# Cross-attention block: maxima matmuls in pairs before pairs of score halves, in place of one and one by turns

## The chip, the cores and the metric

One core of a Trainium2 chip runs the whole program. The metric is the device time of one execution in microseconds (us). The time before is 858.79 us, the median of three runs (858.15 to 860.26).

## What is computed

A transformer block in float32 on 32 batches of 56 query rows and 1500 context rows, 128 wide. The cross-attention has 16 heads of 8. Of the feed-forward's 16 experts the gates leave expert 1 alone.

```python
q = layernorm(x) @ Wq + bq;  k = ctx @ Wk + bk;  v = ctx @ Wv + bv   # split into 16 heads
scores = einsum('bhqd,bhkd->bhqk', q, k) / sqrt(8)
x = x + softmax(scores) @ v (heads merged) @ Wo + bo
x = x + relu(layernorm(x) @ W1[1] + b1[1]) @ W2[1] + b2[1]
```

## The kernel before

Each engine has its program written out by hand, in `block.tensor`, `block.scalar` and so on, with semaphores between them. All work of the attention goes through a loop of steps, one for each batch `b` (`steps`, L205, and `step`, L491 for TensorE, L649 for ScalarE, L825 for VectorE). A step is software-pipelined over three batches: it takes the scores, exponentials and attends of batch `b`, the maxima of batch `b+1` (a pass of scores whose only use is the row maximum that is subtracted later), and the transposes and the key projections of batch `b+2`, with the value projections of `b+1`. With the two steps ahead of the first batch there are 34 steps.

A step has four slots (0 to 3). In a slot TensorE issues six halves of scores (`score`, L444: half `n` is two matmuls of 224 columns into one of the two banks `S_BANK`, for eight heads of one tile of 125 keys), one block of three attends (`attend`, L460: 48 small matmuls), and between them the products of that slot (L401 transposes, L410 keys, L420 values). Into this it weaves the 24 maxima matmuls of the step (`score_max`, L424, L432: 500 columns each, into three banks `X_BANK` in turn). In slot 3 the sums of the batch before are turned (L479) and their inverses spread (L487), and `shift_rows` (L440) turns the shift that the 24 maxima gave.

Where a maxima matmul goes is set by the table `MX_COUNTS`: a row for each slot, a column for each place of `MX_PLACES`. A number in that tuple is the half ahead of which the maxima come; "sums" is ahead of the sums in slot 3, "attend" just ahead of the attends, "early" and "late" ahead of and behind products.

What each waits for:

- a half of scores waits for the exponential of the half two before it, which had its bank (`exped`, L453);
- a maxima matmul waits for the reduce of the one three before it (`max_reduced`, L431);
- ScalarE takes its work in the order of TensorE's: an exponential for each half (`exponent`, L618, L623), copies of the transposes (L638) and of the values (L632), the upper part of the keys (L646);
- VectorE reduces each maxima matmul (`reduce_max`, L797, L799), stores the lower part of the keys (L822), inverts the sums (`invert_sums`, L781: L783, L785) and, after the step's last reduce, splits the shift into three parts in a chain of six small instructions (`split_shift`, L802: L805 to L817). `shift_rows` on TensorE waits for the last of them. The place of `invert_sums` among the reduces is counted from the same table (L836);
- GpSimd and the sync engine's queue pack queries and keys for later steps.

Of the kernel before, what the change touches and what calls it, by code (L numbers as in the profile page):

```python
# [42 lines left out]
def xattn_ffn_kernel(nc, x, ctx, Wk, bk, Wv, bv, Wq, bq, Wo, bo, W1, b1, W2, b2, out):  # L43
# [38 lines left out]


    MX_PLACES = (1, "sums", "attend", 2, 3, "early", 4, 5, "late")
    MX_COUNTS = ((0, 0, 0, 1, 1, 1, 1, 1, 1), (1, 0, 1, 1, 1, 0, 1, 1, 1), (1, 0, 1, 1, 1, 1, 1, 1, 0),
                 (1, 1, 1, 1, 0, 0, 0, 0, 0))
    MX_FIRST = [sum(sum(c) for c in MX_COUNTS[:s]) for s in range(SLOTS + 1)]
    assert MX_FIRST[-1] == MX
    K_LO_AT = {(1, 5): 0, (2, 0): 1, (2, 5): 2}
# [3 lines left out]
    with ExitStack() as es:  # L93
# [102 lines left out]
        def inside(b, d=0):  # L196

            return not isinstance(b.n, int) or 0 <= b.n + d < B
# [146 lines left out]
        def _(pe):  # L345
# [78 lines left out]
            def score_max(b1_, n):  # L424
                c, p = n // PAIRS, n % PAIRS
                if c == 0 and p % 2 == 0:
                    pe.wait_ge(q_packed[p // 2], 16 * PACKS * (b1_.n + 1))
                if c in (0, 2) and p % 2 == 0:
                    pe.wait_ge(k_packed[c // 2][p // 2], 16 * PACKS * (b1_.n + 1))
                if n >= len(X_BANK):  # L430
                    pe.wait_ge(max_reduced, MX * b1_.n + n - len(X_BANK) + 1)  # L431
                mm(ps[0:PC, X_BANK[n % len(X_BANK)], 0:UC], q_mx[:, b1_.par, p // 2, PC * (p % 2):PC * (p % 2) + PC],  # L432
                   k_pack[0:3 * R, b1_.par, p // 2, UC * c:UC * c + UC],
                   start=True, stop=True).then_inc(max_scored, 1)
# [56 lines left out]
            def step(b, in_first=lambda: None):  # L491
                bm, b1_, b2_ = b.plus(-1), b.plus(1), b.plus(2)

                def maxima(slot, place):
                    if inside(b, 1):
                        at = MX_PLACES.index(place)
                        first = MX_FIRST[slot] + sum(MX_COUNTS[slot][:at])
                        for n in range(first, first + MX_COUNTS[slot][at]):
                            score_max(b1_, n)
# [222 lines left out]
        def _(dve):  # L722
# [58 lines left out]
            def invert_sums(bm):  # L781
                dve.wait_ge(sums_turned, bm.n + 1)
                vec.reciprocal(inv_sum[:].rearrange("p i j -> p (i j)"), ps[0:PC, B_BANK, 0:PAIRS]).then_inc(sums_inverted, 1)  # L783
                dve.wait_ge(sums_inverted, 2 * bm.n + 1)
                vec.tensor_tensor(inv_mask[:], inv_sum[:].rearrange("p i (j o) -> p i j o", o=1).broadcast_to([PC, 2, G, R]),  # L785
                                  block_mask[:].rearrange("p i (o r) -> p i o r", o=1).broadcast_to([PC, 2, G, R]),
                                  ALU.mult).then_inc(sums_inverted, 1)
# [37 lines left out]
            def step(b, in_first=lambda: None):  # L825
                bm, b1_, b2_ = b.plus(-1), b.plus(1), b.plus(2)
                for slot in range(SLOTS):
                    if slot == 0 and inside(b, -1):
                        store_acc(bm)
                    for n in range(MX_FIRST[slot], MX_FIRST[slot + 1]):  # L830
                        at = slot, n - MX_FIRST[slot]
                        if at in K_LO_AT and inside(b, 2):
                            store_k_lo(b2_, K_LO_AT[at])
                            if K_LO_AT[at] == 1:
                                in_first()
                        if at == (LAST, sum(MX_COUNTS[LAST][:3])) and inside(b, -1):  # L836
                            invert_sums(bm)
# [80 lines left out]
```

## Time and profile before

| | |
|---|---|
| median of three runs | 858.79 us (858.15 to 860.26) |
| the profiled execution, its own time | 858.04 us |
| its span in the profile | 856.0 us |
| TensorE matmuls busy | 827.1 us, 97% |
| VectorE busy | 681.3 us, 80% |
| ScalarE busy | 553.5 us, 65% |
| GpSimd busy | 267.3 us, 31% |
| granted TensorE clock, mean | 0.994 of full speed |

The span runs from the first to the last instruction that the profile shows; the execution's time has some 2 us around it. Matmuls are pipelined, so their recorded times overlap: what a group of matmuls takes is read from its start to the start of the next group in the timeline. A line of the timeline merges neighbours of one kind, and its duration then runs from the start of the first to the end of the last. PEld is TensorE's weight load, which can run beside the matmul ahead of it.

### The profile page before, as it was taken

Reading aid. Unit: us, or ns where it says so; the run is one execution under the profiler, and the core shown is the slowest. Engines: PE = TensorE matmul, PEld = TensorE weight load, DVE = VectorE, ACT = ScalarE, POOL = GpSimd, SP = SyncE. Lnnn points to the kernel's source line nnn. Section 1 sums busy time; section 2 is a strip of 40 time slices with the busy share of each in tenths; the row PEclk is TensorE's granted clock in tenths of the full one; section 3 lists DMA queues with packets and bytes.
Section 4 is the critical chain, followed back from the end, with each engine's and each line's share of the span. In section 5 each row is a group of like instructions: output and inputs, shape, how many; then the busy total and the mean of one; then the engine's idle time right before and its main releaser. Section 6 shows DMA issues by size and latency. Waiting matters only on the chain.

```text
span 856.0 us, 29927 instructions
## 1 busy us (share of the span) xinstructions
PE 827.1 (97%) x10448; PEld 682.6 (80%) x10448; DVE 681.3 (80%) x1354; ACT 553.5 (65%) x1116; POOL 267.3 (31%) x506
## 2 busy tenths in 40 slices
PE   3789999999999999999999999999999999999988
PEld 2368888888888888888888888888888888888875
DVE  4777888888888888888888878788888878888855
ACT  2456666667676667676666676666667676766663
POOL 6733222333322223333222333332223333222000
PEclk9999999999999999999999999999999999999999
DMA  4665555545555554565555445555554465554101
GB/s 139 165 161 135 138 142 138 142 129 151 141 140 138 141 136 130 136 150 138 142 135 145 131 129 148 141 143 137 139 141 128 130 152 141 143 134 107 34 3 44
DMA packets 58719, 112.11 MB, mean 131 GB/s; under 512 B 19490, under 2 KB 42404, under 8 KB 58692
## 3 DMA queue, kind: packets, MB, share of 16 engines
q1 hardware_dynamic: 46404, 100.72, 46.0%
q0 software_dynamic: 12288, 11.03, 5.2%
q8 instruction: 17, 0.28, 0.1%
q14 instruction: 10, 0.08, 0.0%
HBM read 26.02 MB, written 0.92 MB: 31 GB/s over the span
## 4 chain that ended last, share of the span: by engine, by line
PE 94%; DVE 3%; DMA 1%; ACT 1%; issue 0%; SPq 0%
PE ps L432 23%; PE ps L455 20%; PE ps L470 19%; PE ps L420 10%; PE ps L410 9%; PE ps L401 5%; PE ps L440 2%; DVE mx L799 2%; PE ps L487 2%; DMA ctx_rows<-in_ctx_dram 1%; PE ps L479 1%; PE ps L568 1%; PE ps L576 1%; DVE xn L742 1%; PE ps L361 0%; PE ps L382 0%
## 5 line engine op out<-in xcount | busy, mean ns | idle before, releaser
L799 DVE TENSOR_REDUCE mx<-ps 112x1 f32<-112x500 f32 x768 | 474.9, 671 | 47.7 <-PE ps L432 42.2
L623 ACT ACTIVATE probs<-ps 125x448 f32<-125x448 f32 x768 | 378.8, 550 | 193.9 <-PE ps L455 192.7
L432 PE MATMUL ps<-k_pack,q_mx 96*112 96x500 f32 x768 | 356.7, 466 | 3.3 <-DVE mx L799 2.1
L455 PEld LDWEIGHTS ps<-q_pack,k_pack 128*125 128x125 f32 x1536 | 264.4, 188 | 48.0 <-ACT probs L623 24.8
L455 PE MATMUL ps<-q_pack,k_pack 128*125 128x224 f32 x1536 | 286.6, 279 | 1.7 <-ACT probs L623 1.7
L332 POOL DMA_DIRECT2D q_mx<-q_diag x384 | 189.8, 502 | 30.0 <-POOL q_diag L318 22.4
L313 POOL CAST q_pack<-q_mx 96x896 fp32r<-96x896 f32 x32 | 29.7, 927 | 485.8 <-PE ps L455 477.4
L432 PEld LDWEIGHTS ps<-k_pack,q_mx 96*112 96x112 f32 x768 | 135.8, 177 | 53.1 <-DVE mx L799 31.0
L470 PE MATMUL ps<-probs,v_ext 125*32 125x112 f32 (+1 forms) x6144 | 173.7, 261 | 0.0
L470 PEld LDWEIGHTS ps<-probs,v_ext 125*32 125x32 f32 (+1 forms) x6144 | 141.3, 104 | 26.6 <-issue 22.2
L420 PE MATMUL ps<-wv_sb,ctx_t 128*125 128x128 f32 x768 | 103.5, 278 | 0.0
L410 PE MATMUL ps<-ctx_t,wk_sb 128*128 128x500 f32 x192 | 97.2, 588 | 0.0
L420 PEld LDWEIGHTS ps<-wv_sb,ctx_t 128*125 128x125 f32 x768 | 91.9, 188 | 3.0
L646 ACT ACTIVATE k_hi<-ps,bk_sb 128x500 fp32r<-128x500 f32 x96 | 65.3, 680 | 37.5 <-PE ps L410 37.5
L822 DVE SCALAR_TENSOR_TENSOR k_lo<-ps,bk_sb,k_hi 128x500 fp32r<-128x500 f32 x96 | 70.6, 735 | 19.9 <-ACT k_hi L646 17.9
L632 ACT COPY v_ext<-ps 125x512 f32<-125x512 f32 x96 | 56.4, 587 | 28.3 <-PE ps L420 26.8
L638 ACT COPY ctx_t<-ps 128x500 f32<-128x500 f32 x96 | 53.2, 588 | 16.3 <-PE ps L401 12.7
L401 PE MATMUL ps<-ident,ctx_rows 125*128 125x125 f32 x384 | 52.8, 274 | 7.5 <-DMA ctx_rows<-in_ctx_dram 7.5
L401 PEld LDWEIGHTS ps<-ident,ctx_rows 125*128 125x128 f32 x384 | 44.6, 144 | 10.6 <-issue 8.1
L779 DVE COPY acc_sb<-ps 128x224 f32<-128x224 f32 x32 | 12.6, 392 | 41.7 <-PE ps L470 41.7
L410 PEld LDWEIGHTS ps<-ctx_t,wk_sb 128*128 128x128 f32 x192 | 32.2, 193 | 2.6 <-issue 0.7
L843 DVE CAST q_pack<-ps 32x448 fp32r<-32x448 f32 x32 | 20.1, 629 | 16.6 <-PE ps L440 16.6
(81 smaller groups left out, 362.9 us busy)
## 6 DMA issues: line engine op xcount, KB each, us to landing
k_pack<-k_hi SPq DMA_DIRECT2D x256, 125.0 KB, 2.3
ctx_rows<-in_ctx_dram SPq DMA_DIRECT2D x32, 750.0 KB
k_pack<-k_lo SPq DMA_DIRECT2D x128, 125.0 KB, 2.3
k_pack<-k_hi SPq DMA_DIRECT2D x256, 62.5 KB, 2.0
q_mx<-q_diag POOLq DMA_DIRECT2D x384, 28.0 KB, 2.0
k_pack<-k_lo SPq DMA_DIRECT2D x128, 62.5 KB, 2.1
x_sb<-in_x_dram SPq DMA_DIRECT2D x1, 896.0 KB, 5.4
out_dram<-xn SPq DMA_DIRECT2D x3, 256.0 KB, 2.3
```

The costliest lines, as they stand in the source:

```text
L332: pool.dma_start(q_mx[R * term:R * term + R, b2_.par, g].bitcast(F32), q_diag[R * g:R * g + R, part].rearrange("p i q -> p (i q)").bitcast ...
L401: last = nc.tensor.transpose(ps[:, bank, KP * s:KP * s + KP], ctx_rows[:, b2_.par, UT * u + s], ident[0:KP, 0:KP])
L410: mm(ps[:, K_UNIT[u], 0:UC], wk_sb[:], ctx_t[:, b2_.par, UC * u:UC * u + UC], start=True, stop=True).then_inc(k_projected, 1)
L420: last = mm(ps[0:KP, V_UNIT[u], D * s:D * s + D], ctx_t[:, b1_.par, KP * t:KP * t + KP], wv_sb[:], start=True, stop=True)
L432: mm(ps[0:PC, X_BANK[n % len(X_BANK)], 0:UC], q_mx[:, b1_.par, p // 2, PC * (p % 2):PC * (p % 2) + PC], k_pack[0:3 * R, b1_.par, p // 2, U ...
L455: last = mm(ps[0:KP, S_BANK[half], GC * g:GC * g + GC], k_pack[:, b.par, 2 * half + g, KP * t:KP * t + KP], q_pack[:, b.par, 2 * half + g] ...
L470: last = mm(ps[R * j:R * j + hi - lo, O_BANK, PC * i:PC * i + PC], v_ext[:, b.par, t, j, lo:hi], probs[0:KP, 2 * (t % RING) + j // 2, GC * ...
L623: nc.scalar.activation(probs[0:KP, 2 * (t % RING) + half], ps[0:KP, S_BANK[half], 0:HALF], ACT.Exp, scale=SCALE).then_inc(exped, 1)
L632: copy(dst, src).then_inc(v_stored, 1)
L646: nc.scalar.activation(k_hi[:, UC * u:UC * u + UC], ps[:, K_UNIT[u], 0:UC], ACT.Identity, bias=bk_sb[:]).then_inc(k_hi_stored, 1)
L799: vec.tensor_reduce(mx[:, n % PAIRS, n // PAIRS:n // PAIRS + 1], ps[0:PC, X_BANK[n % len(X_BANK)], 0:UC], AX.X, ALU.max).then_inc(max_redu ...
L822: vec.scalar_tensor_tensor(k_lo[:, cols], ps[:, K_UNIT[u], 0:UC], bk_sb[:], k_hi[:, cols].bitcast(F32), ALU.add, ALU.subtract).then_inc(k_ ...
```

## The change

The table `MX_COUNTS` has other numbers. Each slot still holds as many maxima matmuls as before (6, 7, 7 and 4), so which maxima lie in which slot is the same.

```diff
     MX_PLACES = (1, "sums", "attend", 2, 3, "early", 4, 5, "late")
-    MX_COUNTS = ((0, 0, 0, 1, 1, 1, 1, 1, 1), (1, 0, 1, 1, 1, 0, 1, 1, 1), (1, 0, 1, 1, 1, 1, 1, 1, 0),
-                 (1, 1, 1, 1, 0, 0, 0, 0, 0))
+    MX_COUNTS = ((0, 0, 0, 2, 0, 1, 2, 0, 1), (0, 0, 2, 2, 0, 0, 2, 0, 1), (0, 0, 2, 2, 0, 1, 2, 0, 0),
+                 (0, 2, 0, 2, 0, 0, 0, 0, 0))
```

On TensorE, slot 0 behind its transposes and the start of slot 1, before (L432 is a maxima matmul, each L455 x2 one half of scores, L401 the transposes, L470 the attends):

```order
L401 MATMUL ps<-ident,ctx_rows 128x125 x8
L432 MATMUL ps<-k_pack,q_mx 112x500
L455 MATMUL ps<-q_pack,k_pack 125x224 x2
L432 MATMUL ps<-k_pack,q_mx 112x500
L455 MATMUL ps<-q_pack,k_pack 125x224 x2
L401 MATMUL ps<-ident,ctx_rows 128x125 x4
L432 MATMUL ps<-k_pack,q_mx 112x500
L455 MATMUL ps<-q_pack,k_pack 125x224 x2
L432 MATMUL ps<-k_pack,q_mx 112x500
L455 MATMUL ps<-q_pack,k_pack 125x224 x2
L432 MATMUL ps<-k_pack,q_mx 112x500
L470 MATMUL ps<-probs,v_ext 32x112 x4
```

The same place in the change:

```order
L401 MATMUL ps<-ident,ctx_rows 128x125 x8
L432 MATMUL ps<-k_pack,q_mx 112x500 x2
L455 MATMUL ps<-q_pack,k_pack 125x224 x4
L401 MATMUL ps<-ident,ctx_rows 128x125 x4
L432 MATMUL ps<-k_pack,q_mx 112x500
L455 MATMUL ps<-q_pack,k_pack 125x224 x4
L432 MATMUL ps<-k_pack,q_mx 112x500 x2
L470 MATMUL ps<-probs,v_ext 32x112 x4
```

Half 4 of slot 0 now stands behind two maxima matmuls and not one, and the two halves that open slot 1 follow each other directly.

On TensorE in slot 3, around the sums (L479), before:

```order
L432 MATMUL ps<-k_pack,q_mx 112x500
L479 MATMUL ps<-sum_sel,acc_sb 112x4 x2
L432 MATMUL ps<-k_pack,q_mx 112x500
L470 MATMUL ps<-probs,v_ext 32x112 x4
L470 MATMUL ps<-probs,v_ext 17x112 x4
L470 MATMUL ps<-probs,v_ext 32x112 x4
L470 MATMUL ps<-probs,v_ext 17x112 x4
L470 MATMUL ps<-probs,v_ext 32x112 x4
L470 MATMUL ps<-probs,v_ext 17x112 x4
L432 MATMUL ps<-k_pack,q_mx 112x500
L455 MATMUL ps<-q_pack,k_pack 125x224 x4
```

The same place in the change:

```order
L432 MATMUL ps<-k_pack,q_mx 112x500 x2
L479 MATMUL ps<-sum_sel,acc_sb 112x4 x2
L470 MATMUL ps<-probs,v_ext 32x112 x4
L470 MATMUL ps<-probs,v_ext 17x112 x4
L470 MATMUL ps<-probs,v_ext 32x112 x4
L470 MATMUL ps<-probs,v_ext 17x112 x4
L470 MATMUL ps<-probs,v_ext 32x112 x4
L470 MATMUL ps<-probs,v_ext 17x112 x4
L432 MATMUL ps<-k_pack,q_mx 112x500 x2
L455 MATMUL ps<-q_pack,k_pack 125x224 x4
```

The sums now stand straight ahead of the attends, and the last two maxima of the step, not the last one, stand behind them.

On VectorE in the same slot (L783 and L785 invert the sums; L805 and L809 open the split of the shift), the piece of the difference:

```order
 L799 TENSOR_REDUCE mx<-ps 112x1 x5
 L822 SCALAR_TENSOR_TENSOR k_lo<-ps,bk_sb,k_hi 128x500
-L799 TENSOR_REDUCE mx<-ps 112x1 x5
-L783 RECIPROCAL inv_sum<-ps 112x8
-L785 TENSOR_TENSOR inv_mask<-inv_sum,block_mask 112x256
-L799 TENSOR_REDUCE mx<-ps 112x1
+L799 TENSOR_REDUCE mx<-ps 112x1 x4
+L783 RECIPROCAL inv_sum<-ps 112x8
+L785 TENSOR_TENSOR inv_mask<-inv_sum,block_mask 112x256
+L799 TENSOR_REDUCE mx<-ps 112x1 x2
 L805 TENSOR_REDUCE neg_max<-mx 112x8
 L809 CAST shift<-neg_max 112x8
```

The sums are inverted ahead of the step's last two reduces, not ahead of the last alone.

## Rows read from the trace of the kernel before

**Rows 1.** The page: busy time by engine, and the chain that ended last.

```profile
PE 827.1 (97%) x10448; PEld 682.6 (80%) x10448; DVE 681.3 (80%) x1354; ACT 553.5 (65%) x1116; POOL 267.3 (31%) x506
...
PE 94%; DVE 3%; DMA 1%; ACT 1%; issue 0%; SPq 0%
```

**Rows 2.** The view of waits: who waited for whom, us in total, times, longest.

```profile
PEld ps L455 <- ACT probs L623: 24.8, 95, 0.6
```

**Rows 3.** Timeline of TensorE, slots 0 and 1: start, duration (us), engine, line, tiles, count.

```profile
401.75 0.38 PE L455 MATMUL ps<-q_pack,k_pack 128*125 128x224 f32 x2
401.96 0.39 PE L432 MATMUL ps<-k_pack,q_mx 96*112 96x500 f32 x1
...
403.07 0.38 PE L455 MATMUL ps<-q_pack,k_pack 128*125 128x224 f32 x2
403.28 0.39 PE L432 MATMUL ps<-k_pack,q_mx 96*112 96x500 f32 x1
...
405.33 0.49 PE L432 MATMUL ps<-k_pack,q_mx 96*112 96x500 f32 x1
405.65 0.38 PE L455 MATMUL ps<-q_pack,k_pack 128*125 128x224 f32 x2
```

**Rows 4.** Timeline of TensorE ahead of the first scores.

```profile
32.75 0.93 PE L432 MATMUL ps<-k_pack,q_mx 96*112 96x500 f32 x3 [0.52 <-DVE rows_all L772]
33.52 0.27 PE L401 MATMUL ps<-ident,ctx_rows 125*128 125x125 f32 x1
```

**Rows 5.** Timeline of ScalarE, slots 0 and 1.

```profile
401.37 1.05 ACT L638 COPY ctx_t<-ps 128x500 f32<-128x500 f32 x2
402.31 1.00 ACT L623 ACTIVATE probs<-ps 125x448 f32<-125x448 f32 x2
...
406.15 0.98 ACT L623 ACTIVATE probs<-ps 125x448 f32<-125x448 f32 x2 [1.49 <-PE ps L455]
```

**Rows 6.** Timeline of the weight loads, start of slot 1.

```profile
403.36 0.35 PEld L455 LDWEIGHTS ps<-q_pack,k_pack 128*125 128x125 f32 x2
```

**Rows 7.** Timeline of TensorE, end of slot 2 and slot 3.

```profile
413.75 0.37 PE L455 MATMUL ps<-q_pack,k_pack 128*125 128x224 f32 x2
...
415.20 0.46 PE L455 MATMUL ps<-q_pack,k_pack 128*125 128x224 f32 x2
...
416.17 0.47 PE L479 MATMUL ps<-sum_sel,acc_sb 128*112 128x4 f32 x4
416.49 0.46 PE L432 MATMUL ps<-k_pack,q_mx 96*112 96x500 f32 x1
416.88 1.36 PE L470 MATMUL ps<-probs,v_ext 125*32 125x112 f32 x48
418.17 0.48 PE L432 MATMUL ps<-k_pack,q_mx 96*112 96x500 f32 x1
418.49 0.59 PE L455 MATMUL ps<-q_pack,k_pack 128*125 128x224 f32 x4
418.92 1.04 PE L420 MATMUL ps<-wv_sb,ctx_t 128*125 128x128 f32 x8
...
420.86 0.57 PE L440 MATMUL ps<-ident_bf,shift 112*32 112x112 bf16 x8
```

**Rows 8.** Timeline of ScalarE, end of slot 2.

```profile
414.29 0.97 ACT L623 ACTIVATE probs<-ps 125x448 f32<-125x448 f32 x2
```

**Rows 9.** Timeline of VectorE, slot 3.

```profile
415.08 3.01 DVE L799 TENSOR_REDUCE mx<-ps 112x1 f32<-112x500 f32 x5
418.01 0.20 DVE L783 RECIPROCAL inv_sum<-ps 112x8 f32<-112x8 f32 x1
...
418.69 0.68 DVE L799 TENSOR_REDUCE mx<-ps 112x1 f32<-112x500 f32 x1
...
420.56 0.18 DVE L817 CAST shift<-rest 112x8 bf16<-112x8 f32 x1
```

## The prediction

> **What bounds the kernel.** I read the page first. TensorE is busy for 97% of the span, and the chain that ended last lies on it for 94% [rows 1]. The view of waits asks whether that is work or waiting: the largest entry in which a score's weight load waits for an exponential is 24.8 us in 95 waits, and those are loads, which mostly run beside a matmul [rows 2]. So the matmuls stand end to end, and a change pays or costs in two ways alone: a group takes another time behind another neighbour, or TensorE comes to an instruction before what it waits for is done. Both are read from the timelines of one step (one batch, four slots; of 34, 30 carry all the work that a term needs).
>
> In slots 0 and 1 [rows 3] a half of scores takes 0.21 us to the next start (401.75 to 401.96). A maxima matmul straight after attends pays a weight load that nothing hides: 0.32 (405.33 to 405.65), where maxima in a row take 0.23: three from 32.75 to 33.52 are 0.77, less 0.32 for the first [rows 4]. So **an uncovered load costs 0.09**. ScalarE [rows 5] copies the two transposes from 401.37 to 402.42, and then takes the exponentials of halves 4 and 5 from 402.31 to 403.31. With nothing ahead of it, an exponential starts 0.50 after its scores did (405.65, 406.15). Scores wait for the exponential of the half two before, whose bank they take (the second half of slot 1 for half 5, the last of slot 0): its load starts at 403.36, which is 0.05 after 403.31 [rows 6]. A maxima matmul, from 403.28, still covers that load. That cover is what the change takes away.
>
> **The sum, part by part.** Nothing is added or removed; 768 maxima and 768 halves keep their order within each kind, and every queue issues its DMAs in the order that it had. POOL's queue waits for counts of maxima and of scores, and SP's for POOL; those counts are met some 0.2 us later at most, and what they release is read a step later. Three things move.
>
> *Pairs in place of turns.* Maxima in a row are 0.23 each [rows 4], what one takes before a score, and two halves in a row take 0.43 to the next group (418.49 to 418.92) [rows 7], so 0.21 or 0.22 each as before [rows 3]. I take nothing, with 0.01 a pair either way for the range. The Trainium skill, TensorE: Matmul & The Clock Gate, section Back-to-back issue gap, puts the warm gap at columns over 2.4 GHz and 2.5 ns, so 0.211 for 500 columns. The rows of 0.23 do not reach that; by the rule ten pairs a step would save some 0.15, an estimate, and the result below would be 4.5 us lower.
>
> *Slot 0 into slot 1.* Before, half 4 starts at 401.75, ahead of the second maxima matmul; now it comes behind it, at 401.98. Half 5, the third transpose and the maxima matmul that follow stay where they are. The exponential of half 4 can start at 401.98 + 0.50 = 402.48 and not at 402.31; the copies, done at 402.42, no longer set it. The pair of exponentials takes 1.00 as before and ends at 403.48; 0.05 later, at 403.53, the load of slot 1's second half can go. But that half now follows the first directly and is due at 403.07 + 0.21 = 403.28. It starts 0.25 late, at 403.53, and with its load uncovered takes 0.21 + 0.09, so that the next maxima matmul stands at 403.83 and not at 403.49. **+0.34 a step.** Behind the waiting load the whole of TensorE is queued, so nothing makes it up. It cannot be a gain, since a wait only adds; the least is 0, if the exponentials come sooner than any row shows. The most is 0.46, with half of a maxima matmul's 0.23 on top: the exponential of half 3 also starts later now, and the copies behind it, and so half 4's exponential, may slip.
>
> *Slot 3.* Half 4 of slot 2 moves from 413.75 to 413.98 in the same way [rows 7]; its exponential from 414.29 to 414.48, and the pair, 0.97 long, ends at 415.45 [rows 8]. The load of slot 3's second half goes at 415.50, when that half is due (415.20 and 0.30 for a first half behind values): one uncovered load, +0.09, and the sums (L479) start at 416.26 in place of 416.17. The sums were followed by a maxima matmul 0.32 after their start (416.49), and that one, uncovered, took 0.39 until the attends at 416.88. Now the attends follow the sums. No row shows that neighbour. That maxima matmul took 0.07 more than the 0.32 of one between attends and scores, so I bound the step from sums to attends by 0.32 and 0.39 and take 0.32, the row with the same work ahead. Attends at 416.58; they last 1.29 (416.88 to 418.17); two maxima at 417.87 and 418.19; scores at 418.42, **earlier by 0.07** than 418.49.
>
> But now two maxima, not one, come behind the attends, and VectorE has both to reduce before it can split the shift. A reduce starts 0.20 after TensorE's next group does (418.49, 418.69), and reduces follow each other by 0.585: five take 3.01, the last 0.67 to 0.68 [rows 7, 9]. Before, one reduce was left, at 418.69. Now the first of two starts at 418.39 (the inverse of the sums, moved ahead of both, is done by 418.1: four reduces from 415.08 and 0.68), the second at 418.98: 0.29 later. From there to the end of the split are 2.05 (418.69 to 420.74), then 0.05. So the rows of the shift (L440), which stood at 420.86 with 0.07 to spare, can start at 421.08, while TensorE is there at 420.79. A wait of 0.29 where there was none, **+0.22 a step** against before, the gain of 0.07 and the 0.09 included. Both ends: -0.16 if the chain had slack that the rows do not show and the load cost nothing; +0.29 with the slower step to the attends.
>
> At the start of slot 2 the same two halves stand together, but a projection of keys lies ahead of them, longer than the transposes of slot 0; I take nothing, and 0.09 for the range. Elsewhere the maxima pairs wait for the reduce three back: slots 1 and 2 are 12.1 us (403.07 to 415.20) with 14 reduces, 8.2 us, and VectorE is busy for 80% of the span in all [rows 1]; I cost that at nothing, and what it costs without that slack is a rival below. The first and last steps lack one part or another; both terms have 30 steps.
>
> 30 x (0.34 + 0.22) = 16.8 us. The profiled execution took 858.04: 874.8. The median shown, 858.79, lies 0.75 above it, so **875.6**. By the bounds, 0 - 0.16 and 0.46 + 0.29 a step, it would be 854.0 to 881.3.
>
> **The rivals.** *One of the two waits only.* For: VectorE or ScalarE may run a tenth or two ahead, and each wait is a difference of small numbers. Against: 0.25 and 0.29 are far over the 0.01 that the rows round away. Without the wait for the shift, 0.34 - 0.07 = 0.27 a step, 866.9; without the one for the exponential, 0.22, 865.4.
>
> *Neither, so faster.* The attends behind the sums drop one uncovered neighbour, 0.16 a step with no late load: 858.79 - 4.8 = 854.0. It decides if the exponentials of half 5 end by 403.15 in place of 403.48 and the split of the shift 0.29 sooner. The rows speak against both, as the exponential's start follows its scores and two reduces stand in line. A remainder of the waits that cancels the 0.16 would leave no change.
>
> *The maxima starve.* A pair fills two of three banks at once. If a third matmul waits for one more reduce somewhere in each step, half or all of 0.585 comes on top: 884 to 893. VectorE's 20% without work speaks against it [rows 1].
>
> *Pairs run quicker.* If like neighbours gain even the 0.01 a pair of the range, ten pairs in 30 steps give 3 us: 872.6. The 0.23 of maxima in a row speaks against it. The rule cited above from the Trainium skill's TensorE: Matmul & The Clock Gate (Back-to-back issue gap) is this mechanism at 4.5 us, an estimate.
>
> **How the numbers follow.** Both waits: 0.65, with a range of its own of 870.8 to 879.8 (0.40 to 0.70 a step). One wait 0.13, neither 0.09, cancelled 0.03, starving 0.06, quicker pairs 0.04. The range of 864 to 881 leaves out neither, cancelled and starving, 0.18. A measurement here tells about 0.3% (2.6 us) from no change: faster 0.09; same 0.03; slower 0.65 + 0.13 + 0.06 + 0.04 = 0.88.
>
> **What would show it.** In the timeline after: a gap of about 0.3 between the two halves at the start of slot 1, with the load named as waiting for the exponential; attends directly behind the sums, with L440 idle before it for about 0.3, released by the last cast of the split; steps longer by half a microsecond; the groups' own times unchanged. I am wrong if L440 has no idle time, if the second half of slot 1 starts 0.21 after the first, if maxima in a row take less than 0.22, or if maxima wait for reduces in slots 1 and 2.

## The result, and the profile after

The changed kernel takes 876.17 us, the median of four runs (875.55 to 880.32), against 858.81 us before. The ratio is 1.021 with a 95% interval of 1.0176 to 1.0244: slower, by 17.4 us between the medians. The forecast was 875.6 us, in a range of 864 to 881.

The page after, with busy times and the chain that ended last, as in [rows 1]:

```profile
PE 836.9 (96%) x10448; PEld 679.7 (78%) x10448; DVE 684.2 (78%) x1354; ACT 556.2 (64%) x1116; POOL 267.3 (31%) x506
...
PE 84%; DVE 10%; issue 3%; DMA 1%; ACT 1%; SPq 0%; DVEq 0%
```

Every engine has as many instructions as before, but the span grew from 856.0 to 873.4 us. The granted clock was 0.994 before and 0.996 after, so it is not the clock that made the kernel longer. TensorE's busy time grew by 9.8 us with the same matmuls, so it holds some waiting (which, the second experiment shows). In the chain, VectorE went from 3% to 10% and "issue", time in which an engine waited for nothing that the profile shows, from nothing to 3%: what is new is waiting. In the view of waits the first and the last of these lines grew (who waited for whom, us in total, times, longest):

```profile
PEld ps L440 <- DVE shift L817: 14.9, 32, 1.9
PEld ps L455 <- ACT probs L623: 14.2, 60, 0.6
...
PE ps L440 <- DVE shift L817: 9.2, 32, 1.7
```

Before, the same two were:

```profile
PEld ps L440 <- DVE shift L817: 2.4, 2, 1.9
PE ps L440 <- DVE shift L817: 2.0, 2, 1.7
```

L440 now waits in every step for the last cast of the split. The scores' wait for an exponential has fewer us than before (14.2 against 24.8, the line of [rows 2]), and yet it costs something now and cost next to nothing then, as the timeline shows. Idle time of the loads is no measure, since a load that waits beside a matmul costs nothing.

The timeline shows both places. TensorE after, slot 0 into slot 1 (answers to [rows 3]):

```profile
409.44 0.70 PE L432 MATMUL ps<-k_pack,q_mx 96*112 96x500 f32 x2
409.98 0.60 PE L455 MATMUL ps<-q_pack,k_pack 128*125 128x224 f32 x4
410.42 0.59 PE L401 MATMUL ps<-ident,ctx_rows 125*128 125x125 f32 x4
410.77 0.47 PE L432 MATMUL ps<-k_pack,q_mx 96*112 96x500 f32 x1
411.07 0.91 PE L455 MATMUL ps<-q_pack,k_pack 128*125 128x224 f32 x4
411.82 0.62 PE L432 MATMUL ps<-k_pack,q_mx 96*112 96x500 f32 x2
412.37 1.36 PE L470 MATMUL ps<-probs,v_ext 125*32 125x112 f32 x48
```

And ScalarE beside it (answers to [rows 5]):

```profile
409.37 1.06 ACT L638 COPY ctx_t<-ps 128x500 f32<-128x500 f32 x2
410.47 0.98 ACT L623 ACTIVATE probs<-ps 125x448 f32<-125x448 f32 x2
```

Half 4 starts at 409.98 and its exponential 0.49 later, now after the copies have ended (410.43) instead of running into them. The pair of exponentials ends at 411.45. The two halves that open slot 1 take 0.75 (411.07 to 411.82), where two halves take 0.43 elsewhere [rows 7]: the loss is 0.32. Their weight loads (answers to [rows 6]), those of the first half and then, from another window, those of the second:

```profile
411.07 0.29 PEld L455 LDWEIGHTS ps<-q_pack,k_pack 128*125 128x125 f32 x2 [0.15 <-ACT probs L623]
```

```profile
411.50 0.29 PEld L455 LDWEIGHTS ps<-q_pack,k_pack 128*125 128x125 f32 x2
```

The second half's load goes 0.05 after the exponential of half 5 ends, and 0.43 after the first half began, where 0.21 is usual. So 0.22 of the loss is the late start, and the other 0.10 is the load that no matmul covers. The first half's load, too, now waits for an exponential (that of half 4, which ends at 411.02). That costs nothing more, as the second half waits longer anyway.

TensorE after, slot 3 (answers to [rows 7]):

```profile
424.58 0.47 PE L479 MATMUL ps<-sum_sel,acc_sb 128*112 128x4 f32 x4
424.98 1.36 PE L470 MATMUL ps<-probs,v_ext 125*32 125x112 f32 x48
426.27 0.70 PE L432 MATMUL ps<-k_pack,q_mx 96*112 96x500 f32 x2
426.81 0.60 PE L455 MATMUL ps<-q_pack,k_pack 128*125 128x224 f32 x4
...
428.64 0.60 PE L487 MATMUL ps<-ident,inv_mask 112*128 112x112 f32 x4
429.48 0.57 PE L440 MATMUL ps<-ident_bf,shift 112*32 112x112 bf16 x8 [0.23 <-DVE shift L817]
```

And VectorE beside it (answers to [rows 9]):

```profile
423.41 2.42 DVE L799 TENSOR_REDUCE mx<-ps 112x1 f32<-112x500 f32 x4
425.75 0.20 DVE L783 RECIPROCAL inv_sum<-ps 112x8 f32<-112x8 f32 x1
425.98 0.43 DVE L785 TENSOR_TENSOR inv_mask<-inv_sum,block_mask 112x256 f32<-112x256 f32 x1
426.78 1.26 DVE L799 TENSOR_REDUCE mx<-ps 112x1 f32<-112x500 f32 x2 [0.38 <-PE ps L432]
...
429.24 0.18 DVE L817 CAST shift<-rest 112x8 bf16<-112x8 f32 x1
```

Two reduces stand behind the attends. VectorE was idle for 0.38 ahead of them, so they are late because their matmuls are, and not for VectorE's load. The split ends at 429.42, L440 starts 0.06 after, 0.84 behind the spread (428.64) where it stood 0.53 behind it before.

With group starts on TensorE as marks, a step falls into seven stretches. The table has medians in us over the even steps of the middle of the span (13 steps); odd steps agree within 0.02, but for the stretch from slot 1 to slot 2, which in them is 0.08 shorter before and after alike.

| from, to | before | after | difference |
|---|---|---|---|
| shift (L440) to the attends of slot 0 | 2.00 | 2.00 | 0.00 |
| those to the attends of slot 1 | 5.87 | 6.19 | +0.32 |
| those to the attends of slot 2 | 6.15 | 6.13 | -0.01 |
| those to the sums (L479) | 5.98 | 6.08 | +0.10 |
| sums to the attends of slot 3 | 0.71 | 0.40 | -0.32 |
| those to the spread (L487) | 3.45 | 3.67 | +0.22 |
| spread to shift | 0.53 | 0.83 | +0.30 |
| a step | 24.68 | 25.30 | +0.62 |

From the first L440 to the last the time grew from 761.3 to 780.3 us. Nearly all of what separates these 19.0 us from the span's 17.4 lies in the tail, and is no work of the change (last section).

### The profile page after: what moved, and what is told of

It reads as the page before. It is cut to its first block, busy times and chain, and to the rows that moved or that the text cites. A ratio compares the mean times of both kernels' runs of the same rounds, so it can differ in the third digit from the quotient of the medians.

```text
span 873.4 us, 29927 instructions
## 1 busy us (share of the span) xinstructions
PE 836.9 (96%) x10448; PEld 679.7 (78%) x10448; DVE 684.2 (78%) x1354; ACT 556.2 (64%) x1116; POOL 267.3 (31%) x506
## 4 chain that ended last, share of the span: by engine, by line
PE 84%; DVE 10%; issue 3%; DMA 1%; ACT 1%; SPq 0%; DVEq 0%
PE ps L432 21%; PE ps L470 19%; PE ps L455 18%; PE ps L410 9%; PE ps L420 7%; PE ps L401 5%; DVE mx L799 4%; PE ps L440 2%; DMA ctx_rows<-in_ctx_dram 1%; PE ps L479 1%; DVE shift L809 1%; DVE shift L813 1%; DVE shift L817 1%; PE ps L576 1%; DVE neg_max L805 1%
## 5 line engine op out<-in xcount | busy, mean ns | idle before, releaser
L432 PE MATMUL ps<-k_pack,q_mx 96*112 96x500 f32 x768 | 302.5, 460 | 3.4 <-DVE mx L799 2.3
L455 PEld LDWEIGHTS ps<-q_pack,k_pack 128*125 128x125 f32 x1536 | 224.9, 188 | 42.8 <-ACT probs L623 14.2
L455 PE MATMUL ps<-q_pack,k_pack 128*125 128x224 f32 x1536 | 255.5, 286 | 1.9 <-ACT probs L623 1.9
L432 PEld LDWEIGHTS ps<-k_pack,q_mx 96*112 96x112 f32 x768 | 119.7, 176 | 69.7 <-DVE mx L799 40.4
L470 PE MATMUL ps<-probs,v_ext 125*32 125x112 f32 (+1 forms) x6144 | 173.7, 261 | 0.0
L470 PEld LDWEIGHTS ps<-probs,v_ext 125*32 125x32 f32 (+1 forms) x6144 | 141.3, 104 | 24.2 <-ACT probs L623 11.6
L401 PE MATMUL ps<-ident,ctx_rows 125*128 125x125 f32 x384 | 52.8, 274 | 7.6 <-DMA ctx_rows<-in_ctx_dram 7.6
L401 PEld LDWEIGHTS ps<-ident,ctx_rows 125*128 125x128 f32 x384 | 44.6, 144 | 10.8 <-issue 8.2
```

Source lines behind the costliest of these rows:

```text
L401: last = nc.tensor.transpose(ps[:, bank, KP * s:KP * s + KP], ctx_rows[:, b2_.par, UT * u + s], ident[0:KP, 0:KP])
L455: last = mm(ps[0:KP, S_BANK[half], GC * g:GC * g + GC], k_pack[:, b.par, 2 * half + g, KP * t:KP * t + KP], q_pack[:, b.par, 2 * half + g] ...
L470: last = mm(ps[R * j:R * j + hi - lo, O_BANK, PC * i:PC * i + PC], v_ext[:, b.par, t, j, lo:hi], probs[0:KP, 2 * (t % RING) + j // 2, GC * ...
```

## The experiments

Theory: two waits and no other cost. At the start of slot 1 the exponential of half 5 is late, because half 4 comes later, and a maxima matmul no longer covers the load that waits for it. In slot 3 two reduces and not one stand between the attends and the split. Rival: a pair costs by itself, so the loss follows the number of pairs (ten in a step). Each run below stands beside runs of the kernel before on the same chip; where the comparison is with the changed kernel, 876.17 us is its median above.

**Slot 3 as before.** All else as changed:

```diff
-                 (0, 2, 0, 2, 0, 0, 0, 0, 0))
+                 (1, 1, 1, 1, 0, 0, 0, 0, 0))
```

> The table of the change with the row of slot 3 alone as before (sums, maxima matmul, attends, one maxima matmul behind them); 8 of the 10 pairs of maxima are left. Two waits: the wait for the split of the shift goes, and with it the late second half of slot 3; the wait of 0.33 us a step at the start of slot 1 stays. 30 steps by 0.31 to 0.34 over before: 868 to 869 us. Rival (pairs cost by themselves, alike wherever they stand): 8 tenths of the 17.4 us are left, 872.7 us. In the trace L440 has no idle time by the first, and by the rival the groups of maxima or scores take longer than before.

868.87 us, 1.0113 of before (1.0098 to 1.0129), as the two waits say and not as the rival does. The stretch to the attends of slot 1 is still 6.19; those of slot 3 are those of before (0.71, 3.45, 0.53), and so is the one to the sums (5.98). The chain on its page is that of before again (PE 94%, DVE 3%), though 0.32 a step is still lost: the chain shows the wait for the shift and not the one for the exponential.

**Slot 0 and the start of slot 1 as before.** Slot 3 as changed:

```diff
-    MX_COUNTS = ((0, 0, 0, 2, 0, 1, 2, 0, 1), (0, 0, 2, 2, 0, 0, 2, 0, 1), (0, 0, 2, 2, 0, 1, 2, 0, 0),
+    MX_COUNTS = ((0, 0, 0, 1, 1, 1, 1, 1, 1), (1, 0, 1, 2, 0, 0, 2, 0, 1), (0, 0, 2, 2, 0, 1, 2, 0, 0),
```

> The table of the change with the row of slot 0 as before and the first two maxima of slot 1 by turns again (scores, maxima, scores, maxima, attends), all else as changed; 7 of the 10 pairs are left. Two waits: the exponential of the half before starts at its old time, and a maxima matmul covers the load again, so the wait at the start of slot 1 is gone; that of L440 stays. 30 steps by 0.28 to 0.31 over before: 867 to 868 us. Rival (pairs cost by themselves): 7 tenths of 17.4 us are left, 871 us.

867.89 us, 1.0099 (1.0083 to 1.0116). The stretch to the attends of slot 1 is back at 5.87, and that from spread to shift still has 0.83. TensorE's busy time is 828.3 us, near the 827.1 of before, so most of its growth to 836.9 was the wait for the exponential, which the profile counts as busy.

**Both edits.**

> Both edits at once: slot 0, the start of slot 1 and slot 3 as before, and five pairs left in the rest of slot 1 and in slot 2. Two waits: nothing is left to wait for, 858 to 859.5 us, no different from before. Rival (pairs cost by themselves): half of 17.4 us is left, 867.5 us. If the two waits overlap in their causes, the sum of what the two single edits give back is more or less than what both give.

859.27 us, 1.0007 (0.9997 to 1.0017): no difference from before, with five of the ten pairs still there. That rules the rival out. The single edits gave back 7.3 and 8.3 us, both together 16.9; what is over 15.6 is within the intervals. In the traces, from the first L440 to the last, it is 9.1 and 9.0, and 18.6 for both.

**Slot 3 alone.** The table of before with the last row as changed:

```diff
-                 (1, 1, 1, 1, 0, 0, 0, 0, 0))
+                 (0, 2, 0, 2, 0, 0, 0, 0, 0))
```

> The table of before with the row of slot 3 alone as changed. Two waits: the attends come 0.32 sooner behind the sums, a second maxima matmul behind them costs 0.22, L440 waits 0.30; the late second half of slot 3 stays away, since half 4 of slot 2 is not moved. 30 steps by 0.20 over before: 864 to 865.5 us. Rival (half of the cost of slot 3 came from the rest of the change): under 862 us.

864.6 us, 1.0068 (1.0049 to 1.0087), as expected. The stretch from the attends of slot 2 to the sums is 5.98 as before, not 6.08. It was 5.98 in the first experiment too, where half 4 of slot 2 is as late as in the change but a maxima matmul stands between the two halves that open slot 3. So the 0.10 is paid only where both are there, a late half 4 and no cover; neither alone costs anything in that place.

**Slot 0 alone as before**, which leaves the two halves of slot 1 side by side:

```diff
-    MX_COUNTS = ((0, 0, 0, 2, 0, 1, 2, 0, 1),
+    MX_COUNTS = ((0, 0, 0, 1, 1, 1, 1, 1, 1),
```

> The changed table with the row of slot 0 alone as before: half 4 is no longer late, but no maxima matmul stands between the two halves at the start of slot 1. Two waits: the load goes at its old time, 0.05 behind the exponential of half 5, 0.08 later than the half is due, and is uncovered: 0.16 a step in place of 0.33, so 30 times 0.17 under the changed kernel, 870.5 to 871.5 us. Rival a (the late half 4 is all of it): 866 us. Rival b (the missing cover is all of it): 876 us.

872.26 us, 1.0173 (1.0139 to 1.0207). That is 0.8 us over what was expected, while both rivals are farther off. The interval reaches 876.0, the time of rival b, so the trace decides. The stretch to the attends of slot 1 is 6.06 and not 6.19: of the 0.32, 0.19 is the missing cover alone, and the late half 4 adds 0.13 to it. No run has that half late with the cover kept in slot 1; in slot 3 it then cost nothing. TensorE's timeline has the two halves, two maxima and the attends:

```profile
409.91 0.78 PE L455 MATMUL ps<-q_pack,k_pack 128*125 128x224 f32 x4
410.52 0.62 PE L432 MATMUL ps<-k_pack,q_mx 96*112 96x500 f32 x2
411.07 1.36 PE L470 MATMUL ps<-probs,v_ext 125*32 125x112 f32 x48
```

The halves take 0.61 (409.91 to 410.52), where they took 0.75 in the changed kernel and take 0.43 without a wait.

**A shorter exponential.** The order of the change, TensorE untouched:

```diff
+                cols = GC if n == SU - 2 and inside(b, -1) else HALF
-                nc.scalar.activation(probs[0:KP, 2 * (t % RING) + half], ps[0:KP, S_BANK[half], 0:HALF], ACT.Exp,
+                nc.scalar.activation(probs[0:KP, 2 * (t % RING) + half, 0:cols], ps[0:KP, S_BANK[half], 0:cols], ACT.Exp,
```

> The changed order untouched, but the exponential of half 4 of slot 0 is taken of 224 of its 448 columns, from the second batch on. TensorE's program is the same. Two waits: the exponential of half 5 then starts as soon as its own scores allow, 0.50 after them, some 0.2 us sooner, and the second half of slot 1 waits that much less: 0.33 a step becomes 0.10 to 0.15, so 869 to 871 us. Rival (the order on TensorE itself costs this, not ScalarE's lateness): 876 us, no change. Left out: half of one exponential of a step.

872.25 us, 1.0154 (1.0134 to 1.0174). The time is 1.3 us over what was expected, the stretch is as expected: 6.00, so 0.13 of the 0.32 is left. Here is ScalarE's pair of exponentials with the shorter one first, and then, on TensorE, the two halves that wait for it (lines behind the edit have a number one higher):

```profile
408.54 0.79 ACT L624 ACTIVATE probs<-ps 125x224 f32<-125x224 f32 x2
```

```profile
409.13 0.73 PE L455 MATMUL ps<-q_pack,k_pack 128*125 128x224 f32 x4
```

The pair is 0.79 long and not 0.98, and 0.19 is also what the stretch to the attends lost (6.19 to 6.00). So with TensorE's order unchanged, what ScalarE saved came back in full: the wait is for ScalarE.

**A shorter reduce.** The order of the change again:

```diff
+                cols = UC // 2 if n == MX - 1 else UC
-                vec.tensor_reduce(mx[:, n % PAIRS, n // PAIRS:n // PAIRS + 1], ps[0:PC, X_BANK[n % len(X_BANK)], 0:UC], AX.X,
+                vec.tensor_reduce(mx[:, n % PAIRS, n // PAIRS:n // PAIRS + 1], ps[0:PC, X_BANK[n % len(X_BANK)], 0:cols], AX.X,
```

> The changed order untouched, but the last of the 24 reduces of a step reads 250 of its 500 columns; TensorE's program is the same. Two waits: the split of the shift ends some 0.26 us sooner and L440 waits 0.03 to 0.05 instead of 0.30: 30 times 0.26 under the changed kernel, 868 to 869 us. Rival (L440 is late for another reason, as TensorE's own order or the spread of the inverses): 876 us. Left out: half of the columns of one maximum.

869.7 us, 1.0132 (1.0107 to 1.0158), where 868 to 869 was expected. The pair of reduces is shorter by 0.26, and L440 stands 0.57 to 0.58 behind the spread in place of 0.83 (first VectorE, whose lines have a number one higher, then TensorE):

```profile
423.11 1.00 DVE L800 TENSOR_REDUCE mx<-ps 112x1 f32<-112x500 f32 x2 [0.38 <-PE ps L432]
```

```profile
424.97 0.60 PE L487 MATMUL ps<-ident,inv_mask 112*128 112x112 f32 x4
425.55 0.57 PE L440 MATMUL ps<-ident_bf,shift 112*32 112x112 bf16 x8
```

What VectorE saved, TensorE got back in full, so the wait is for the reduces behind the attends; 0.04 of it is left.

**One maxima matmul fewer in slot 3.** The change has one gain in it: attends straight behind the sums, 0.71 to 0.40. The price was the second reduce. This kernel has the order of before, keeps one maxima matmul behind the attends, and moves one to the end of slot 2:

```diff
-    MX_COUNTS = ((0, 0, 0, 1, 1, 1, 1, 1, 1), (1, 0, 1, 1, 1, 0, 1, 1, 1), (1, 0, 1, 1, 1, 1, 1, 1, 0),
-                 (1, 1, 1, 1, 0, 0, 0, 0, 0))
+    MX_COUNTS = ((0, 0, 0, 1, 1, 1, 1, 1, 1), (1, 0, 1, 1, 1, 0, 1, 1, 1), (1, 0, 1, 1, 1, 1, 1, 1, 1),
+                 (1, 1, 0, 1, 0, 0, 0, 0, 0))
...
-    K_LO_AT = {(1, 5): 0, (2, 0): 1, (2, 5): 2}
+    K_LO_AT = {(1, 5): 0, (2, 0): 1, (2, 6): 2}
```

> The table of before, but one maxima matmul of slot 3 moved to the end of slot 2, behind the values, so that slot 3 has the attends straight behind the sums and still one maxima matmul behind them; the last store of the lower keys on VectorE goes one reduce later, into what was an idle time of 0.55 us. Theory: attends behind sums save 0.09 us a step as in the change, and the chain of the shift now starts no later than before, so nothing is given back: 30 steps by 0.09 under before, 856 us, a ratio of 0.997. Rival (the 0.09 is eaten by the load that is uncovered behind the values, or VectorE is late elsewhere): 858.8 us or more.

854.33 us, 0.9942 of before (0.9928 to 0.9955): faster than both kernels, and 1.7 us under the 856 that was expected. TensorE and VectorE in its slot 3:

```profile
414.92 0.47 PE L479 MATMUL ps<-sum_sel,acc_sb 128*112 128x4 f32 x4
415.32 1.36 PE L470 MATMUL ps<-probs,v_ext 125*32 125x112 f32 x48
416.61 0.48 PE L432 MATMUL ps<-k_pack,q_mx 96*112 96x500 f32 x1
...
418.77 0.60 PE L487 MATMUL ps<-ident,inv_mask 112*128 112x112 f32 x4
419.30 0.57 PE L440 MATMUL ps<-ident_bf,shift 112*32 112x112 bf16 x8
```

```profile
409.38 3.76 DVE L799 TENSOR_REDUCE mx<-ps 112x1 f32<-112x500 f32 x6
413.05 0.73 DVE L822 SCALAR_TENSOR_TENSOR k_lo<-ps,bk_sb,k_hi 128x500 fp32r<-128x500 f32 x1
...
419.00 0.18 DVE L817 CAST shift<-rest 112x8 bf16<-112x8 f32 x1
```

The sixth reduce fills the idle time that VectorE had ahead of its store of the lower keys, the split ends at 419.18, 0.12 ahead of L440, and L440 is 0.53 behind the spread again. A step is 24.60 us against 24.68, some 2.4 us in 30 steps. The first L440 to the last takes 758.5 us and not 761.3, and the span is 3.1 us shorter; the runs say 4.3 us. What is over 3.1 us no view shows.

## Why the prediction came out as it did

*Pairs at no cost of their own.* Held. Two maxima behind other work take 0.54 (409.44 to 409.98, 426.27 to 426.81), so 0.32 and 0.22, as in [rows 4] within 0.01, and the kernel with five pairs left is as fast as before. The gap of 0.211, an estimate for 500 columns from the formula in the Trainium skill (TensorE: Matmul & The Clock Gate, Back-to-back issue gap), is not reached in either trace: the closest two maxima start 0.220 apart.

*Slot 0 into slot 1, +0.34.* It measured +0.32, and in the parts that were named: the second half starts 0.22 late (0.25 was said), and its uncovered load is 0.10 (0.09). The missing cover alone is 0.19, the late half 4 on top of it 0.13, and what a shorter exponential saves comes back one for one. That the first half's load would wait as well was not said; it cost nothing.

*Slot 3, +0.22.* It measured +0.30 (+0.10, -0.32, +0.22 and +0.30), and this is the step that was off. The late second half of slot 3 came as said (+0.10 for 0.09), and so did the wait of L440 (0.30 for 0.29). The term that failed is the step from the sums to the attends, taken as 0.32 from the row in which a maxima matmul follows the sums. With attends there it is 0.40, just outside the bounds of 0.32 and 0.39. The attends need more behind the sums than a maxima matmul does, and since the reduces hang on the attends, the 0.08 is paid in full.

*Start of slot 2, and maxima that starve: nothing.* Held. The stretch from slot 1 to slot 2 has -0.01, the shift to the attends of slot 0 none, and slot 2 loses nothing when slot 3 alone is put back (5.98), so no maxima matmul there costs time.

*The sum.* 30 steps by 0.56 were 16.8 us; by the table and the odd steps (25.19 less 24.59) it is some 0.61 a step, 18.3 us in 30 steps. That the total fell within a microsecond of the forecast is in part luck: the tail gave back 1.7 us (from the last L440 to the end of the span 43.6 before, 41.9 after), which nothing in the prediction had.

## What to carry to other kernels

Where an engine issues in order, a move that adds no work can still cost what it uncovers: look for what had hidden each wait, and for what else stands in line behind the producer that is now late. Between a producer and a wait, count the links that lie behind the moved instruction. Here one more link (a reduce of 0.585 us), in a chain with 0.07 to spare, used up the 0.32 that the attends had gained and cost 0.21 a step besides (24.89 with slot 3 alone changed, 24.68 before). And take the good part alone: of the edits here one gained, and it was worth having once its price was moved to where the other engine was idle.

## What the hardware showed that was not expected

- Behind the sums (matmuls of four columns) a maxima matmul starts 0.32 after the first of them, but attends 0.40 after it. A neighbour that no row shows is not the row that looks most like it.
- The tail differs between the two profiled executions by the clock that TensorE was granted, at the same work and after the same waits. The view of stretches, before (us, busy time of the engines, granted clock, DMA):

```profile
837.80:840.90 3.10, 3.10 (x6) 1.31 (x5) 2.85 (x6) 1.27 (x2) 0.00 (x0) 0.55 0.00 0
```

and after, the same four matmuls of L568 and what is beside them:

```profile
856.60:858.30 1.70, 1.70 (x6) 0.76 (x5) 1.67 (x6) 1.12 (x2) 0.00 (x0) 1.00 0.00 0
```

Before, the clock stood mostly at the lower of its two levels, 1.2 GHz, and the stretch took 3.10 us; after, it stood at 2.4 GHz for 1.70. In both, TensorE had waited for VectorE a few times just ahead (0.60, 0.81 and 0.33 us). So 1.4 us of the difference between two profiles can be the tail's clock alone. It does not go with the change: of the ten kernels' profiles, four have a tail of 41.9 us (the change, slot 3 as before, the shorter reduce, slot 0 as before) and a clock of 1.00 in the first 1.70 us of these four matmuls. The other six, the kernel before among them, have 43.1 to 43.6 us and 0.50 there.
